# The identity read from memory, x loaded first and in pieces, late loads between table stores, and every third column selected on ScalarE

### What is the reference?

```python
h = jnp.maximum(_layernorm(x, axis=-1), 0.0)
...
h = jnp.einsum('nd,rdo->rno', x, weight_relation)
src = edge_index[1]
dst = edge_index[0]
msg = h[edge_type, src]
msg = msg * edge_norm[:, None]
out = jax.ops.segment_sum(msg, dst, num_segments=dim)
out = out + x @ root
...
x = x + ...
```

### What does the change do?

The identity matrix comes from memory as an input and not from GpSimd, and VectorE derives the centring matrix from it. The first four groups of x are the first load, and x comes in five pieces and a remainder. Edge weights, the last two quarters of the relation weights, the root matrix and the limits are loaded between table stores and no longer at the start. Chunk 1 of the layer norm has a centring bank of its own, and chunk 0 its own bank for sums of squares. VectorE's low parts of chunk 0 and of the first weights move from the first sort into the key arithmetic, and other interleaving points shift. ScalarE builds the selection of every third column and no longer of every fourth. The small constants are set by VectorE.

```diff
-X_PARTS = 3
+X_CUTS = (0, 4, 8, 16, 24)
...
-ACT_EVERY, ACT_AHEAD = 4, 3
+ACT_EVERY, ACT_AHEAD = 3, 3
...
-WAY_W_LOW_AT = 1
-WAY_LOW_AT, LOW_AT = {2: 0, 4: 1}, {4: 3, 12: 4, 20: 5, 27: 6}
-WAY_RSTD_AT, RSTD_AT = {3: 0, 6: 1}, {0: 2, 8: 3, 15: 4, 23: 5, 31: 6}
-W_LOW_AT = {17: 1}
-KEYS_AT, COUNT_AT, WEIGHTS_AT, OUTSIDE_AT = 4, 6, 46, 52
-HIGH_AT = {10: 1, 32: 2, 48: 3}
-ROOT_HIGH_AT = 34
-ROOT_AT = {54 + 4 * i: i for i in range(CHUNKS)}
+LATE_LOADS, LOAD_WEIGHTS_AT, LOAD_REST_AT = {6: 2, 9: 3}, 3, 12
+WAY_LOW_AT, LOW_AT = {0: 1, 4: 2}, {6: 4, 13: 5, 21: 6}
+WAY_RSTD_AT, RSTD_AT = {1: 1, 7: 2}, {2: 3, 10: 4, 17: 5, 25: 6}
+W_LOW_AT = {15: 1}
+KEYS_AT, COUNT_AT, WEIGHTS_AT, OUTSIDE_AT = 7, 8, 50, 54
...
-WARM = 12
+WARM = 4
...
+    def center_bank(i):
+        return 2 if i == 1 else 1
+
+    def var_bank(i):
+        return 0 if i else 3
...
         @block.sync
         def _(sp):
-            for i, a in enumerate((src, dst, edge_type)):
-                sp.dma_start(e_int[0:WIDE_ROWS, i, :],
-                             a[0:WIDE_ROWS * SLOTS].rearrange("(p c) -> p c", c=SLOTS)).then_inc(edges_in, 16)
-
             def load_x(k):
-                sp.dma_start(x_sb[:, k * per:(k + 1) * per, :],
-                             x[k * per * P:(k + 1) * per * P, :].rearrange("(g p) f -> p g f", p=P)).then_inc(x_in[k], 16)
+                a, b = x_parts[k]
+                sp.dma_start(x_sb[:, a:b, :], x[a * P:b * P, :].rearrange("(g p) f -> p g f", p=P)).then_inc(x_in[k], 16)
 
             def load_w(q):
                 t0, n = STEPS[q]
                 sp.dma_start(w_raw[:, t0 * FEAT:(t0 + n) * FEAT].rearrange("d (r o) -> d r o", o=FEAT),
                              w_rel[t0:t0 + n].rearrange("r d o -> d r o")).then_inc(w_in[q], 16)
 
+            def load_weights():
+                for a, b in ((0, WIDE_ROWS), (WIDE_ROWS, FULL_IN_ROWS)):
+                    sp.dma_start(e_w[a:b, :],
+                                 edge_weight[a * SLOTS:b * SLOTS].rearrange("(p c) -> p c", c=SLOTS)).then_inc(weights_in, 16)
+                sp.dma_start(e_w[FULL_IN_ROWS:IN_ROWS, 0:TAIL_EDGES],
+                             edge_weight[FULL_IN_ROWS * SLOTS:EDGES].rearrange("(p c) -> p c", p=1)).then_inc(weights_in, 16)
+
             load_x(0)
+            for i, a in enumerate((src, dst, edge_type)):
+                sp.dma_start(e_int[0:WIDE_ROWS, i, :],
+                             a[0:WIDE_ROWS * SLOTS].rearrange("(p c) -> p c", c=SLOTS)).then_inc(edges_in, 16)
             load_w(0)
-            for k in range(1, X_PARTS):
+            for k in range(1, len(X_CUTS) - 1):
                 load_x(k)
             sp.wait_ge(pads_ready, 5)
             for a, b in ((0, WIDE_TAIL), (WIDE_TAIL, TAIL_NODES)):
                 sp.dma_start(x_sb[a:b, FULL_GROUPS, :],
                              x[FULL_GROUPS * P + a:FULL_GROUPS * P + b, :]).then_inc(x_in[-1], 16)
-            for q in range(1, len(STEPS)):
-                load_w(q)
+            load_w(1)
 
 
             for u, (t0, n, g) in enumerate(units):
+                if u in LATE_LOADS:
+                    load_w(LATE_LOADS[u])
+                if u == LOAD_WEIGHTS_AT:
+                    load_weights()
+                if u == LOAD_REST_AT:
+                    sp.dma_start(root_raw, root).then_inc(root_in, 16)
+                    sp.dma_start(limit[:], limits.partition_broadcast(P)).then_inc(limit_in, 16)
...
-            nc.gpsimd.memset(ident[:], 0.0).then_inc(const_ready, 1)
-            pool.wait_ge(const_ready, 1)
-            nc.gpsimd.affine_select(out=ident[:], in_=ident[:], compare_op=ALU.not_equal, fill=1.0, base=0,
-                                    pattern=[[-1, P]], channel_multiplier=1).then_inc(const_ready, 1)
-            pool.wait_ge(const_ready, 2)
-            nc.gpsimd.tensor_scalar(center[:], ident[:], -1.0 / FEAT, None, ALU.add).then_inc(const_ready, 1)
...
+            act.dma_start(ident[:], eye).then_inc(ident_in, 16)
...
-            for a, b in ((0, WIDE_ROWS), (WIDE_ROWS, FULL_IN_ROWS)):
-                act.dma_start(e_w[a:b, :],
-                              edge_weight[a * SLOTS:b * SLOTS].rearrange("(p c) -> p c", c=SLOTS)).then_inc(weights_in, 16)
-            act.dma_start(e_w[FULL_IN_ROWS:IN_ROWS, 0:TAIL_EDGES],
-                          edge_weight[FULL_IN_ROWS * SLOTS:EDGES].rearrange("(p c) -> p c", p=1)).then_inc(weights_in, 16)
-            act.dma_start(root_raw, root).then_inc(root_in, 16)
-            act.dma_start(limit[:], limits.partition_broadcast(P)).then_inc(limit_in, 16)
...
             copy_x(0)
-            w_high(0)
             relu_h(0)
             square(0)
+            w_high(0)
+            act.wait_ge(biases_ready, BIASES)
+            root_var(0)
             copy_x(1)
-            act.wait_ge(const_ready, BIASES)
-            root_var(0)
             relu_h(1)
             square(1)
...
             def center_x(i):
                 n = len(in_chunk(i)) * P
                 pe.wait_ge(xT_copied, i + 1)
-                if i:
-                    pe.wait_ge(hT_lo_ready, i)
-                nc.tensor.matmul(psum[:, 1, 0:n], center[:], xT[:, i % 2, 0:n], start=True, stop=True).then_inc(centered, 1)
+                if i == 0:
+                    pe.wait_ge(center_ready, 1)
+                if i >= 2:
+                    pe.wait_ge(hT_lo_ready, i if i > 2 else 1)
+                nc.tensor.matmul(psum[:, center_bank(i), 0:n], center[:], xT[:, i % 2, 0:n], start=True, stop=True).then_inc(centered, 1)
...
             turn_x(0)
             center_x(0)
+            sum_squares(0)
             turn_x(1)
-            sum_squares(0)
             center_x(1)
...
+            dve.wait_ge(ident_in, 16)
+            nc.vector.tensor_scalar(center[:], ident[:], -1.0 / FEAT, None, ALU.add).then_inc(center_ready, 1)
...
+            h_low(0)
             dve.wait_ge(key_step, 4)
             nc.vector.tensor_scalar(e_hi, e_low, float(FIRST_ROWS), float(TURN_BITS), ALU.is_ge,
                                     ALU.mult).then_inc(key_step, 1)
+            w_low(0)
+            less_root(0)
...
-                if i == WAY_W_LOW_AT:
-                    w_low(0)
...
-            h_low(2)
+            h_low(3)
```

More of the change, by code:

```diff
@@ L99 @@
 CHUNKS = -(-GROUPS // CHUNK)
-WAY_W_LOW_AT = 1
-WAY_LOW_AT, LOW_AT = {2: 0, 4: 1}, {4: 3, 12: 4, 20: 5, 27: 6}
-WAY_RSTD_AT, RSTD_AT = {3: 0, 6: 1}, {0: 2, 8: 3, 15: 4, 23: 5, 31: 6}
-W_LOW_AT = {17: 1}
-KEYS_AT, COUNT_AT, WEIGHTS_AT, OUTSIDE_AT = 4, 6, 46, 52
-HIGH_AT = {10: 1, 32: 2, 48: 3}
-ROOT_HIGH_AT = 34
-ROOT_AT = {54 + 4 * i: i for i in range(CHUNKS)}
+LATE_LOADS, LOAD_WEIGHTS_AT, LOAD_REST_AT = {6: 2, 9: 3}, 3, 12
[3 more added lines that the diff above has]
+KEYS_AT, COUNT_AT, WEIGHTS_AT, OUTSIDE_AT = 7, 8, 50, 54
+HIGH_AT = {12: 1, 30: 2, 46: 3}
+ROOT_HIGH_AT = 36
+ROOT_AT = {56 + 4 * i: i for i in range(CHUNKS)}
 ROOT_ADD_AT = {6 + 4 * i: i for i in range(CHUNKS)}
@@ L154, in windows, with build @@
     return found
-def build(nc, x, src, dst, edge_type, edge_weight, w_rel, root, limits, out):
+def build(nc, x, src, dst, edge_type, edge_weight, w_rel, root, limits, eye, out):
     table_rows = nc.dram_tensor("table", (GROUPS * P * RELS, FEAT), F32, kind="Internal").ap()
@@ L169, in build @@
     done = sorted(range(len(banks)), key=lambda b: (last_col[b], -b))
-    per = FULL_GROUPS // X_PARTS
-    x_parts = [(k * per, (k + 1) * per if k < X_PARTS - 1 else GROUPS) for k in range(X_PARTS)]
-    assert FULL_GROUPS % X_PARTS == 0
+    x_parts = list(zip(X_CUTS[:-1], X_CUTS[1:])) + [(FULL_GROUPS, GROUPS)]
+    assert X_CUTS[-1] == FULL_GROUPS and GROUPS - FULL_GROUPS == 1
     def in_chunk(i):
         return range(CHUNK * i, min(GROUPS, CHUNK * (i + 1)))
+    def center_bank(i):
+        return 2 if i == 1 else 1
+    def var_bank(i):
+        return 0 if i else 3
     def nodes_of(i):
@@ L292, in build @@
         const_ready = sem("const_ready")
+        ident_in = sem("ident_in")
+        biases_ready = sem("biases_ready")
+        center_ready = sem("center_ready")
         pads_ready = sem("pads_ready")
@@ L295, in build @@
         weights_in = sem("weights_in")
-        x_in = [sem(f"x_in{k}") for k in range(X_PARTS)]
+        x_in = [sem(f"x_in{k}") for k in range(len(x_parts))]
         limit_in = sem("limit_in")
@@ L348, in build @@
         CHECKED = 5
-        CONSTS, BIASES = 11, 8
+        CONSTS, BIASES = 4, 4
         SORT_OPS, KEY_OPS = 3, 7
@@ L512, in relu_h @@
                 act.wait_ge(centered, i + 1)
-                nc.scalar.activation(hT_hi[:, nodes_of(i)], psum[:, 1, 0:n], ACT.Relu).then_inc(hT_hi_ready, 1)
+                nc.scalar.activation(hT_hi[:, nodes_of(i)], psum[:, center_bank(i), 0:n], ACT.Relu).then_inc(hT_hi_ready, 1)
             def square(i):
@@ L518, in square @@
                     act.wait_ge(summed, i)
-                nc.scalar.activation(sq[:, 0:n], psum[:, 1, 0:n], ACT.Square).then_inc(squared, 1)
```

(46 more changed lines are left out.)

### Where does the old version spend its time?

The page is one execution under the profiler, slowest core; times in us unless marked ns, Lnnn a source line. Parts: engine busy times, 40 slices in busy tenths (PEclk is TensorE's granted clock), DMA queues, the critical chain, the costliest instruction groups (busy, mean ns, idle before and its releaser), DMA issues.

```text
span 627.7 us, 9242 instructions
## 1 busy us (share of the span) xinstructions
PE 568.1 (91%) x2782; PEld 451.3 (72%) x2782; DVE 541.8 (86%) x1187; ACT 435.9 (69%) x765; POOL 423.8 (68%) x433
## 2 busy tenths in 40 slices
PE   3999999999996999999999999998988999778974
PEld 2777667788664778887888877777777777667842
DVE  5989997998803999999999999999999999666663
ACT  2687777666775876777767888878788787555542
POOL 3300077777776777777777777777777777777772
PEclk9999999999996999999999999999999999765565
DMA  9667899999995212212121222121122221222221
GB/s 236 206 262 290 353 347 367 353 335 350 379 389 190 52 50 53 54 47 52 50 52 51 52 52 55 52 70 49 52 70 53 68 51 51 67 55 51 54 67 43
DMA packets 39159, 86.77 MB, mean 138 GB/s; under 512 B 8634, under 2 KB 19240, under 8 KB 39108
## 3 DMA queue, kind: packets, MB, share of 16 engines
q1 hardware_dynamic: 25332, 58.32, 24.3%
q0 software_dynamic: 13312, 27.29, 17.0%
q10 hardware_dynamic: 464, 0.54, 0.4%
HBM read 32.09 MB, written 54.03 MB: 137 GB/s over the span
## 4 chain that ended last, share of the span: by engine, by line
POOL 27%; issue 27%; PE 23%; DMA 16%; DVE 3%; ACT 2%; POOLq 1%; ACTq 0%
POOL ring L438 27%; DMA ring<-table,ring_idx 12%; PE psum L706 7%; PE psum L708 6%; PE psum L707 6%; DMA table<-stage 4%; ACT stage L562 2%; PE psum L661 1%; DVE sel L1086 1%; DMA ring<-in_edge_type 1%; PE psum L670 1%; DVE m_lo L1074 1%; PE psum L723 0%; PE psum L722 0%; PE psum L721 0%
## 5 line engine op out<-in xcount | busy, mean ns | idle before, releaser
L438 POOL DMA_INDIRECT ring<-table,ring_idx x416 | 412.8, 992 | 169.9 <-issue 116.1
L1086 DVE TENSOR_SCALAR sel<-iota,src_abs 128x582 fp32r<-128x582 uint16 (+38 forms) x312 | 292.7, 938 | 5.1 <-issue 4.7
L754 PE MATMUL psum<-sel,m_hi 128*128 128x512 f32 (+45 forms) x733 | 198.2, 365 | 36.4 <-DVE m_lo L1074 30.6
L754 PEld LDWEIGHTS psum<-sel,m_hi 128*128 128x128 f32 x733 | 120.0, 202 | 92.8 <-DVE m_lo L1074 84.1
L754 PE MATMUL psum<-sel,m_lo 128*128 128x512 f32 (+45 forms) x733 | 179.2, 339 | 0.0
L1074 DVE SCALAR_TENSOR_TENSOR m_lo<-ring,wgt,m_hi 128x128 fp32r<-128x128 f32 x416 | 133.3, 339 | 52.4 <-ACT m_hi L583 32.3
L583 ACT ACTIVATE m_hi<-ring,wgt 128x128 fp32r<-128x128 f32 x416 | 135.6, 388 | 49.4 <-DMA ring<-table,ring_idx 43.5
L562 ACT ACTIVATE stage<-psum,rstd 128x1024 f32<-128x1024 f32 x100 | 111.4, 1117 | 48.4 <-PE psum L708 40.1
L594 ACT ACTIVATE stage<-iota,src_abs 128x582 f32<-128x582 uint16 (+33 forms) x104 | 91.7, 881 | 70.0 <-PE psum L754 70.0
L754 PEld LDWEIGHTS psum<-sel,m_lo 128*128 128x128 f32 x733 | 128.0, 205 | 8.6
L597 ACT ACTIVATE w_hi<-stage,one 128x582 fp32r<-128x582 f32 (+33 forms) x104 | 92.1, 885 | 3.4
(11 more groups left out here) (111 smaller groups left out, 277.2 us busy)
## 6 DMA issues: line engine op xcount, KB each, us to landing
table<-stage SPq DMA_DIRECT2D x100, 512.0 KB, 4.2
ring<-table,ring_idx POOLq DMA_INDIRECT x416
ring<-in_L_gnn_weight_relation SPq DMA_DIRECT2D x4, 512.0 KB, 6.9
x_sb<-in_x SPq DMA_DIRECT2D x3, 512.0 KB, 8.2
out<-x_sb SPq DMA_DIRECT2D x6, 256.0 KB
limit<-limits ACTq DMA_DIRECT2D x1, 208.0 KB, 7.0
ring<-in_src SPq DMA_DIRECT2D x1, 192.0 KB
ring<-in_dst SPq DMA_DIRECT2D x1, 192.0 KB
```

The costliest lines, as they stand in the source:

```text
L438: nc.gpsimd.indirect_dma_start(out=rows[:, s, :], out_offset=None, in_=from_rows, in_offset=bass.IndirectOffsetOnAxis(ap=ring_idx[:, s:s + ...
L754: last = nc.tensor.matmul(acc[:, a:e], part[:, c % MRING, :], chosen[:, a - lo:e - lo], start=False, stop=False, skip_group_check=True)
L1086: return nc.vector.tensor_scalar(sel[:, slot, 0:hi - lo].rearrange("p (t c) -> p t c", c=third), some, src_abs[:, c:c + 1], None, ALU.is_e ...
```

### What were the times without the change?

| what | us |
| --- | --- |
| measured, median of 3 (lowest, highest) | 634.21 (633.91, 635.82) |
| the profiled execution's own time | 629.61 |
| its span | 627.7 |
| TensorE matmul busy | 568.1 (91%) |
| VectorE busy | 541.8 (86%) |
| ScalarE busy | 435.9 (69%) |
| GpSimd busy (gathers alone) | 423.8 (412.8) |
| table copies by ScalarE, first and last start | 20.1 and 189.7 |

### What was predicted before the run?

The prediction took GpSimd's gathers to set the end, moving with the moment the table is complete. Its sum was 634.2 less 4.5 (front) less 0.7 (gather pace), 629.0 us; range 625.5 to 633.0.

### Faster or slower?

Faster: a run takes 2.4% less time than it did.

The kernel went from 634.35 us (633.91 to 635.82) to 619.92 us (617.44 to 620.29), medians of four runs each: 14.4 us less, a ratio of 0.976 with a 95% interval of 0.973 to 0.979.

What follows compares the result with a forecast made beforehand.

Steps and rivals of the forecast that it cites:

- what bounds the kernel: GpSimd's 416 back-to-back row gathers set the end; 326 follow the complete table, so the end moves with its completion.
- at most 1 us from a lighter VectorE: Gathers on GpSimd: ScalarE selecting every third column may free GpSimd a little, at most 1 us; 0.7 in the sum.
- 4.5 us from an earlier table: Kernel's front: low parts done by about 12 to 13 us bring the first table copy about 4 to 5 us forward.
- the units then follow at their old spacing: Table units after the first: with TensorE full at 20 to 30 us, they keep their spacing; moved loads fit among stores.
- The strongest way to slower: Low parts stall VectorE's key arithmetic; indices come after 79 us, gathers slide 2 us or more: 637 us; slower 0.08.

### Why was the prediction right about the path and wrong about both sizes?

**The main cause.** The change made the kernel 14.4 us faster (634.35 to 619.92) mainly because ScalarE's building the selection matrix of every third column (128 edges) and no longer of every fourth shortens the steps of GpSimd's gathers, one per column, after the table of features is complete: from 1.290 to 1.258 us per step. Over 325 steps that is 10.6 us; the profiled spans differ by 9.8 us (627.7 and 617.9), as the rest became 0.8 us longer. With that one constant changed in the kernel before, the pace was 1.257 us and the time 622.9 us against 631.62 us on the same chip. With all the rest of the change and the old constant it stayed at 1.293 us, and the time was 628.92 us.

**Right: what bounds the kernel.** GpSimd's gathers set the end, and the end moves with the moment of the complete table. With TensorE's gaps at the start filled, the first gather after the table came 4.3 us earlier (197.44 to 193.17) and the time fell by 4.4 us (619.14 to 614.70).

**Wrong: "It may free GpSimd a little: at most 1 us from a lighter VectorE."** The forecast was 629.0 us (625.5 to 633.0) and had 0.7 us for this; it measured 10.6 us in the profiles. The step saw VectorE 98.83 us busy of 100 beside gathers at 1.28 us each, held that a lighter VectorE relieves an engine that isn't last, and gave no working for its 1 us. The 1.28 us already contained waits of the gathers for VectorE. A gather takes 0.94 us when nothing holds it; before the change 50 of 326 were longer, up to 1.45 us, and 13.5 us were lost in this way. All 50 ended 0.82 us (within 0.05) after the end of a low-part instruction (it forms the weighed rows less their high part) that VectorE was running 0.1 us into the gather, or after the second where two ran back to back. That instruction reads two matrices from SBUF. When the low part was made by an instruction of the same size with one SBUF input, 1.2 us were lost, 1.252 us per step, and the kernel of before took 621.02 us (631.62 without this) with ScalarE still at every fourth column and VectorE 97.59 us busy of 100. So what holds the gathers is the low part as it was made, not how full VectorE is. That its two inputs are the reason is not shown alone, since the other instruction also differs in kind and took 315 ns instead of 339.

The Trainium skill has a rule that fits, in "SBUF — State Buffer", section "Who interferes with whom": a VectorE instruction with two SBUF inputs contends with a GpSimd instruction that reads SBUF. The traces agree, with 13.5 us lost with two inputs and 1.2 us with one; the indices that a gather reads lie in SBUF.

**Why a third helps more than its share.** VectorE loses only 34 of 312 selections (now 278), 11%, while the lost time falls from 13.5 to 2.9 us (all over 0.944 us per gather). The columns that ScalarE selects put two low parts next to each other on VectorE. With every fourth column, in a stretch of wide selections, that pair came every 5.4 us, four gathers need 5.00 us, and each fourth gather waited out the difference. With every third no such step lasted: four long gathers in a row came 3.84 us apart, three need 3.75 us, and the hold was 0.1 us; elsewhere VectorE now waited for ScalarE's high parts (14.6 us from 200 to 500 us, none before), and long gathers came at no steady distance. In all, 33 of the 50 long gathers waited for the second of a pair before, and 5 of 31 after. The two met nearly as often, with a low part running 0.1 us into 95 gathers before and 90 after; what changed is that fewer of these were held, and more briefly. Why, is not shown. All this is read from the traces; no run changed the length of VectorE's cycle alone, so whether another share would fall into a worse step is open.

**Wrong: 4.5 us from an earlier table.** The forecast was that the low parts of the first activations and weights, done early, bring the first table copy (ScalarE's copy of a finished unit of the table out of TensorE's banks) 4 to 5 us forward, and that the lead lasts. The low parts came early as forecast (done at 12.15 us instead of 17.42) and the first unit's products started at 14.10 us instead of 18.10. But the step "the units then follow at their old spacing" failed. TensorE ran those products at half pace, 0.43 us apart instead of 0.23, until about 22 us. The first table copy was 2.4 us early (17.75 against 20.14), the second only 0.5 us (22.01 against 22.49); by the 13th copy nothing was left (46.12 against 46.02), and the table was released at 198.09 us against 197.45. Before the change 12 transposes of the identity ran back to back from 9.15 us, followed by four of x, and the first centring product of the layer norm, at 13.45 us, took 1.12 us. The change keeps four of them and leaves TensorE gaps of 0.7 to 1.2 us between its short bursts; the same product, at 6.26 us, took 2.07 us. With 3, 5 and 3 transposes put into these gaps the products were 0.23 us apart from the first unit on, the second copy started at 16.71 us, and on the same chip the kernel took 614.70 us instead of 619.14. So the full pace is worth 4.4 us, about the size forecast for the earlier table, and the changed kernel in these executions doesn't collect it.

How much of it is lost differs between executions: with the old constant and the same start, TensorE's pace rose at 18.6 us instead of 22.3, the second copy started at 20.3 us, and the table was released at 196.00 us. That kernel took 628.92 us, 2.7 us below the one before.

**The strongest way to slower** (the gathers' indices come after 79 us, and all gathers slide) did begin: the indices came at 74.69 us instead of 69.75. It cost nothing, as the first gather was still released by a store, at 76.50 us; 1.8 us of the 7 us of slack were left.

**What stays open.** The profiled execution of the kernel before took 629.61 us, 4.7 us less than its median, while that of the changed kernel (619.71) lies at its median. So the traces show 9.8 of the 14.4 us, and where the remaining 4.6 us of the timed executions lie can't be seen. On one chip ScalarE's every third column alone was worth 8.7 us (631.62 to 622.9) and all the rest alone 2.7, together 11.4; on another the whole change was worth 12.8 (631.97 to 619.14). The kernel before spreads over 8.5 us on one chip (628.24 to 636.76, 13 runs), the changed one over 2.9 us (617.44 to 620.29, 4 runs); varying holds would fit, but that is only argued.

### What carries over to other kernels?

When GpSimd issues a gather per step and sets the end, compare the mean length of a gather with its shortest, and look what VectorE runs a tenth of a microsecond into the long ones: an instruction with two SBUF inputs there can cost its remaining time (in the kernel before it held 50 of the 95 gathers that had one), and a repeating pattern can make it happen every cycle. An earlier start of TensorE's work is worth its microseconds only if TensorE is at full pace by then; read the pace from the distance between products of one shape, and try filling short gaps ahead of the first large products, which here took 4.4 us off.

### What did the runs show of the hardware that was not expected?

A gather is held only by what VectorE began before or with it: in the kernel before, a low-part instruction (or two back to back) that started 0.05 to 0.12 us into a gather held none of 17, while one that started up to 0.2 us ahead of it and ran on past 0.22 us held 33 of 35. In the changed kernel such a start ahead held only 14 of 28, so the place alone doesn't decide; what else does is open.

The granted clock of the profile did not show TensorE's half pace at the start. The window of the changed kernel that holds the slow products has 1.00, the higher level (columns: bounds, length, busy us and instructions of TensorE's products, TensorE's weight loads, VectorE, ScalarE and GpSimd, granted clock, DMA share, GB/s):

```profile
13.00:22.00 9.00, 8.98 (x24) 6.69 (x25) 5.78 (x16) 2.46 (x4) 8.15 (x1) 1.00 0.31 98
```

The products of 512 columns in it start 0.43 us apart, nearly twice as far as later (0.23), which would fit the lower one; that it was the clock is inferred from the pace and the cure, and no row shows it.
